# Two interleaved pivot chains become one chain on 128 partitions

**Trace summary.** One profiled execution on the slowest core, in us unless ns is written; L12 is line 12 of the kernel. 1 busy time (PEld: TensorE's weight loads), 2 busy tenths in 40 slices (PEclk: granted clock), 3 DMA queues, 4 the chain that ended last, 5 costly groups with the idle time before them and its releaser, 6 DMA issues.

```text
span 225.9 us, 4855 instructions; the slowest of 8 cores (220.8 to 225.9 us)
## 1 busy us (share of the span) xinstructions
PE 195.8 (87%) x1533; PEld 123.2 (55%) x1533; DVE 153.9 (68%) x799; ACT 131.0 (58%) x362; POOL 69.2 (31%) x160
## 2 busy tenths in 40 slices
PE   1929997999994999899999899969989999878990
PEld 0915775677471544365666657725333433767870
DVE  0694698567985957568878729998787541686921
ACT  2731675977999439943536224882858889304500
POOL 2771165000076904130011104234444454060000
PEclk9985799569996555555555999997999999999997
DMA  2999999969599898611003000000000000000001
GB/s 29 220 257 283 217 235 264 198 80 245 112 247 93 29 96 94 82 18 23 3 1 20 0 3 0 1 3 0 0 3 3 1 4 6 0 0 3 0 27 32
DMA packets 9125, 16.57 MB, mean 73 GB/s; under 512 B 2110, under 2 KB 6887, under 8 KB 8808
## 3 DMA queue, kind: packets, MB, share of 16 engines
q1 hardware_dynamic: 7592, 13.48, 28.1%
q0 software_dynamic: 1504, 2.73, 10.0%
HBM read 12.43 MB, written 0.29 MB: 56 GB/s over the span
## 4 chain that ended last, share of the span: by engine, by line
PE 46%; DVE 13%; DMA 12%; ACT 12%; issue 8%; SPq 4%; POOL 2%; POOLq 0%; ACTq 0%; DVEq 0%
DMA bf<-in_b_fold 12%; PE ps L1211 6%; PE ps L1458 5%; PE ps L1312 5%; PE ps L1602 3%; PE ps L1594 3%; PE ps L1444 2%; PE ps L1257 2%; ACT a_prob L1016 2%; SPq L377 2%; PE ps L1432 2%; PE ps L1232 1%; PE ps L1384 1%; PE ps L1383 1%; PE ps L1188 1%
## 5 line engine op out<-in xcount | busy, mean ns | idle before, releaser
L1312 PE MATMUL ps<-ident 128*128 128x128 f32 x258 | 42.1, 317 | 0.0
L1312 PEld LDWEIGHTS ps<-ident 128*128 128x128 f32 x258 | 36.6, 221 | 5.3 <-issue 4.6
L1016 ACT ACTIVATE a_prob<-ps 128x1024 f32<-128x1024 f32 x32 | 31.4, 1027 | 10.8 <-PE ps L1444 10.8
L1458 PE MATMUL ps<-a_prob,a_x 128*32 128x256 f32 x256 | 20.9, 401 | 1.0 <-POOL a_x L652 0.8
L1211 PE MATMUL ps<-a_wh,a_x 128*128 128x288 f16 x72 | 21.7, 367 | 0.0
L718 ACT ACTIVATE inv_root<-z_rcp 64x1 f32<-64x1 f32 x64 | 12.5, 196 | 11.4 <-DVE z_rcp L1645 10.9
L725 ACT ACTIVATE r_rows<-z_blk,inv_root 64x9 f32<-64x9 f32 (+3 forms) x64 | 18.2, 288 | 0.0
L729 ACT ACTIVATE a<-ps 128x288 f32<-128x288 f32 (+7 forms) x28 | 10.5, 387 | 8.3 <-PE ps L1214 5.6
L1444 PE MATMUL ps<-a_mod 64*128 64x256 f16 x128 | 14.1, 277 | 0.8 <-DVE a_mod L1956 0.6
L1664 DVE SCALAR_TENSOR_TENSOR z_blk<-z_prod,z_rcp,z_blk 64x63 f32<-64x63 f32 (+6 forms) x56 | 13.9, 248 | 0.9
L1717 DVE SCALAR_TENSOR_TENSOR m_blk<-m_prod,m_rcp,m_blk 64x64 f32<-64x64 f32 (+6 forms) x56 | 14.1, 252 | 0.4
(11 more groups left out here) (335 smaller groups left out, 459.3 us busy)
## 6 DMA issues: line engine op xcount, KB each, us to landing
a_prob<-in_W_fold SPq DMA_DIRECT2D x1, 2304.0 KB, 26.4
a_mod<-in_w_mod SPq DMA_DIRECT2D x1, 1944.0 KB, 11.9
a_prob<-in_w SPq DMA_DIRECT2D x1, 1296.0 KB, 8.6
a_x<-in_x_own SPq DMA_DIRECT2D x1, 1152.0 KB, 32.3
a_mod<-in_w SPq DMA_DIRECT2D x1, 1152.0 KB, 14.5
a_x<-in_x_t SPq DMA_DIRECT2D x1, 1024.0 KB, 14.1
a_w<-in_w_qkv SPq DMA_DIRECT2D x1, 864.0 KB
a_w<-a_prob POOLq DMA_DIRECT2D x3, 216.0 KB, 3.7
```

The lines of the kernel that those rows point to most:

```text
L1016: act.activation(prob[:, n % SLOTS, :], ps[:, slot:slot + 2, :].rearrange("p a q -> p (a q)"), ACT.Exp, scale=HD ** -0.5).then_inc(exp_don ...
L1312: pe.matmul(ps[:, bank, 0:P128], ident[:, :], ident[:, :], start=True, stop=True)
L1458: mm = pe.matmul(ps[32 * h:32 * h + 32, 4 + u // 2, OWN * (u % 2):OWN * (u % 2) + OWN], v_op[:, t, HG * u + h, :], prob[:, n % SLOTS, at:a ...
```

**Timings so far.**

- time, median of 3 runs: 229.77 us (228.4 to 229.82)
- profiled execution, slowest core: span 225.9 us
- spans of the cores: 220.8 to 225.9 us
- PE busy: 195.8 us, 87%
- idle matmuls, L1312: 258, 42.1 us
- DVE busy: 153.9 us, 68%, 799 instructions
- ACT busy: 131.0 us, 58%, 362 instructions
- POOL busy: 69.2 us, 31%
- ACT L718 and L725, the 64 roots and the 64 scaled rows: 12.5 + 18.2 us

**Reference program.**

```python
U, _ = jnp.linalg.qr(P)                  # P is 288 x 64
R = expm(A)                              # A: skew, 64 x 64, from silu(cond) @ W.T + b
z = einsum('btn,nd->btd', x, U)
x = x + einsum('btd,nd->btn', z @ R - z, U)
mod = silu(c) @ w_mod + b_mod            # six shifts, scales and gates of 288
xn = _ln(x) * (1 + sc_msa) + sh_msa      # then attention, 16 heads of 18 over 1024 tokens
q, k = _ln(q, g_q), _ln(k, g_k)
x = x + g_msa * (softmax(q k^T * HD ** -0.5) v @ w_proj + b_proj)
x = x + g_mlp * (gelu((_ln(x) * (1 + sc_mlp) + sh_mlp) @ w1 + b1) @ w2 + b2)
```

**Modification.** Z lies on partitions 0 to 63 and M on 64 to 127, M one block (8 pivots) behind, so that one VectorE instruction serves a pivot of both. A pivot is five instructions, each on what the one before it left: sign, signed row, reciprocal, product, subtract (three in step 0, where there is only Z). There are nine steps of a block each, and one trip between two steps. The trip adds the change of the next block to columns replicated ahead of it, by an outer product on VectorE. ScalarE takes the roots of eight pivots in one instruction, and the scaled rows go to the other 64 partitions through TensorE. The idle matmuls between the pivots are gone (`CHAIN_IDLE` is zero); work beside the chain is issued in whole pieces ahead of a trip. The token means are summed by 40 matmuls. The weights `w_mod` are loaded in two parts, and loads are in another order. The splits of `w_proj`, `w1` and `w2` move behind the chain, to ScalarE, VectorE and GpSimd; `prob` has 4 slots for 8 and `k_op` and `q_op` have other arenas.

The core of the diff (in the functions of VectorE only the new side is shown):

```diff
-SLOTS = 8
+SLOTS = 4
...
-CHAIN_IDLE = ((7, 0, 1, 5, 3, 1, 2), (4, 14, 2, 1, 3, 1, 3), (4, 10, 0, 1, 3, 0, 0), (0, 10, 0, 4, 0, 0, 1)) + ((0, 0, 0, 0, 0, 0, 0),) * 4
-IDLE_BANKS = (5, 5, 5, 7) + (3,) * 4
+CHAIN_IDLE = ((0, 0),) * 9
...
+        rows_acc, cols_acc = ps[:, 0, 0:D + BLK], ps[:, 0, D + BLK:2 * (D + BLK)]
+        Z, AT = rows_acc[0:D, 0:D], cols_acc[0:D, 0:D]
+        M, N = rows_acc[D:P128, BLK:], cols_acc[D:P128, BLK:]
+        rep = ps[:, 2, 0:BLK * BLK]
+        turn_a, turn_s, turn_g = ps[0:BLK, 1, 0:3 * D], ps[0:BLK, 5, 0:2 * D], ps[0:BLK, 4, 0:2 * BLK]
+        r_moved = ps[D:P128, 4, P128:P128 + BLK * (BLK + 1)]
...
+            def whole_w2(m):
+                ms = slice(3 * m, 3 * m + 3)
+                if m == 0:
+                    pool.wait_ge(w2_loaded, 16)
+                pool.tensor_scalar(w2_sb[:, ms, :], w2_sb[:, ms, :], SCALE, None, ALU.mult).then_inc(w2_scaled, 1)
...
+                act.activation(blk[sides(u), here, BLK, 0:BLK], rows_acc[sides(u), cols], ACT.Copy)
+                both = ps[0:D, 0, 0:2 * (D + BLK)].rearrange("p (s c) -> p s c", s=2)[:, :, cols]
+                act.activation(blk[0:D, here, 0:BLK, BLK:BLK + 2].rearrange("p a s -> p s a"), both, ACT.Copy).then_inc(own_ok, 1)
...
+            for u in range(STEPS):
+                beside_elimination(u)
+                if u < BLOCKS:
+                    roots(u)
+                    keep_rows(u)
+                    if u < BLOCKS - 1:
+                        keep_factors(u)
+                    keep_roots(u)
+                    if u < BLOCKS - 1:
+                        own(u + 1)
+            for t in (6, 7):
+                token_sums(t)
...
+                pe.matmul(turn_a[:, 0:P128], blk[:, here, 0:BLK, BLK], ident, start=True, stop=True)
+                pe.matmul(turn_a[:, P128:], blk[0:D, here, 0:BLK, BLK + 1], eye, start=True, stop=True).then_inc(a_turned, 1)
...
+                    pe.matmul(turn_g.rearrange("p (s a) -> p s a", s=2), scaled[side, :], both, start=True, stop=True).then_inc(g_turned, 1)
+                    pe.matmul(turn_s, scaled[side, :], ident[side, :], start=True, stop=True).then_inc(s_turned, 1)
...
+                pe.wait_ge(outer_ok, u + 1)
+                for half, side in enumerate((slice(0, D), slice(D, P128))):
+                    if (half == 0 and u < BLOCKS - 1) or (half == 1 and u > 0):
+                        mm = pe.matmul(rep[side], neg_ones[:, :], outer[:, half, :, :], start=False, stop=True, skip_group_check=True)
+                mm.then_inc(repped, 1)
+            def update_next(u):
+                pe.wait_ge(s_kept, u + 1)
+                here, other = slice(BLK * (u + 1), BLK * (u + 2)), slice(D + BLK * u, D + BLK * (u + 1))
+                if u > 0:
+                    pe.matmul(cols_acc[D:P128, here], a_rows[:, D:2 * D], s_rows[:, other], start=False, stop=False, skip_group_check=True)
+                    pe.matmul(rows_acc[D:P128, here], s_rows[:, D:2 * D], a_rows[:, other], start=False, stop=False,
+                              skip_group_check=True).then_inc(m_updated, 1)
+                pe.matmul(Z[:, here], s_rows[:, 0:D], a_rows[:, here], start=False, stop=False, skip_group_check=True)
+                pe.matmul(AT[:, here], a_rows[:, 2 * D:3 * D], s_rows[:, here], start=False, stop=False,
+                          skip_group_check=True).then_inc(z_updated, 1)
...
+            def ahead_of_old(u):
+                if u == 0:
                     basis_means()
+                elif u == 1:
+                    modulation(0, MOD_FIRST)
+                elif u == 3:
                     weight_sums()
+                elif u == 4:
+                    for part in range(4):
+                        angles(part)
+                elif u == 5:
+                    modulation(1, MOD_LATER)
+                    coordinates(0)
+                elif u == 6:
+                    expm_round(1)
+                    coordinates(1)
+                elif u == 7:
+                    expm_round(5)
+                    basis_weights(1)
+                    basis_column()
+                    expm_round(6)
+                elif u == 8:
+                    expm_round(9)
+                    fill(A0_PASSES * 2)
+                    expm_round(10)
+                    fill(A0_PASSES * 2)
+                    expm_round(11)
+                    fill(A0_PASSES * 2)
+            def behind_old(u):
+                if u == 1:
+                    modulation_columns(0)
+                elif u == 3:
                     shifted_bias()
+                elif u == 5:
+                    lower_half()
+                    modulation_columns(1)
+                    skew_matrix()
+                    basis_weights(0)
+                    expm_round(0)
+                elif u == 6:
+                    expm_round(2)
+                    token_means()
+                    expm_round(3)
+                    pe.wait_ge(mrow_step, 2)
+                    expm_round(4)
+                elif u == 7:
+                    expm_round(7)
+                    fill(A0_PASSES * A0_BESIDE[0])
+                    expm_round(8)
+            replicate_old(0)
+            for u in range(STEPS):
+                if 0 < u < BLOCKS:
+                    update_rest(u - 1)
+                keep_clock(CHAIN_IDLE[u][0], 5)
+                ahead_of_old(u)
+                if u < BLOCKS:
+                    replicate_old(u + 1)
+                keep_clock(CHAIN_IDLE[u][1], 5)
+                behind_old(u)
+                if u < BLOCKS:
+                    turn_rows(u)
+                    turn_factors(u)
+                    move_roots(u)
+                    replicate_change(u)
+                    if u < BLOCKS - 1:
+                        update_next(u)
+            turn_basis()
...
+            def pivot_sign(u, k):
+                at = BLK * u + k
+                ready(u, k)
+                dve.tensor_scalar(sgn[sides(u), at:at + 1].bitcast(I32), blk[sides(u), u % Z_SLOTS, k, k:k + 1].bitcast(I32),
+                                  SIGN_BIT, ONE_BITS, ALU.bitwise_and, ALU.bitwise_or).then_inc(sgn_ok, 1)
+            def signed_row(u, k):
+                at, end = BLK * u + k, BLK + 1 if u < BLOCKS else BLK
+                here = blk[sides(u), u % Z_SLOTS, k, k:end]
+                dve.wait_ge(sgn_ok, signed(u) + k + 1)
                 if k == 0:
+                    dve.wait_ge(r_kept_ok, u)
+                    if u < BLOCKS:
+                        dve.wait_ge(own_ok, u + 1)
+                dve.scalar_tensor_tensor(out=here, in0=here, scalar=sgn[sides(u), at:at + 1], in1=r_kept[sides(u), k, k:end],
+                                         op0=ALU.mult, op1=ALU.add).then_inc(row_ok, 1)
+            def reciprocal(u, k):
+                at = BLK * u + k
+                if u > 0:
+                    dve.wait_ge(row_ok, signed(u) + k + 1)
+                else:
+                    ready(u, k)
+                dve.reciprocal(rcp[sides(u), at:at + 1], blk[sides(u), u % Z_SLOTS, k, k:k + 1]).then_inc(rcp_ok, 1)
+            def product(u, k):
+                here = blk[sides(u), u % Z_SLOTS, :, :]
+                rows, cols = (BLK + 1, BLK + 2) if u < BLOCKS else (BLK, BLK)
+                n, m, parts = rows - 1 - k, cols - 1 - k, here.shape[0]
+                if k == 0 and u < BLOCKS:
+                    dve.wait_ge(own_ok, u + 1)
+                dve.tensor_tensor(prod[sides(u), 0:n, 0:m], here[:, k + 1:rows, k:k + 1].broadcast_to([parts, n, m]),
+                                  here[:, k:k + 1, k + 1:cols].broadcast_to([parts, n, m]), ALU.mult).then_inc(prod_ok, 1)
+            def subtract(u, k):
+                at = BLK * u + k
+                rows, cols = (BLK + 1, BLK + 2) if u < BLOCKS else (BLK, BLK)
+                rest = blk[sides(u), u % Z_SLOTS, k + 1:rows, k + 1:cols]
+                dve.wait_ge(prod_ok, (BLK - 1) * u + k + 1)
+                dve.scalar_tensor_tensor(out=rest, in0=prod[sides(u), 0:rows - 1 - k, 0:cols - 1 - k], scalar=rcp[sides(u), at:at + 1], in1=rest,
+                                         op0=ALU.mult, op1=ALU.subtract, reverse1=True).then_inc(sub_ok, 1)
+            def factors(u):
+                side, cols = sides(u), slice(BLK * u, BLK * u + BLK)
+                dve.wait_ge(rcp_ok, BLK * u + BLK)
+                dve.tensor_tensor(scaled[side, :], blk[side, u % Z_SLOTS, BLK, 0:BLK], rcp[side, cols], ALU.mult).then_inc(factor_ok, 1)
...
+            spread(0)
+            load(0)
+            for u in range(STEPS):
+                for k in range(BLK):
+                    if u > 0:
+                        pivot_sign(u, k)
+                    if u == BLOCKS and k == BLK - 1:
+                        break
+                    if u > 0:
+                        signed_row(u, k)
+                    reciprocal(u, k)
+                    if k < BLK - 1:
+                        product(u, k)
+                        subtract(u, k)
```

(138 more changed lines are left out.)

764 lines of the change are left out of this document (270 added, 494 removed).

**After the run.** New time over old: 1.092, so slower.

The changed kernel takes 250.2 us (median of 4; 249.65 to 251.97) against 229.8 us (228.4 to 231.36). The ratio is 1.092, with a 95% interval of 1.084 to 1.100: it is slower by 20.4 us.

What follows compares the result with a forecast made beforehand. Until 128.9 us the two pivot chains and, late, TensorE's work beside them were taken as the bound; 97 us follow. 229.8 less 7 for the chain plus 2 for splits gave about 225 us, range 212 to 236.

Steps and rivals of the forecast that it cites:

- Behind the chain, splits of weights give back 1 to 2 us: Behind the chain: weight splits on ScalarE, VectorE and GpSimd were to cost 1 to 2 us of the gain.
- The chain ends near 122 us: End of the pivot chain: with steps 5 to 8 at 15 us each, it was to come 7 us earlier.
- The pivots: On VectorE: 0.78 us plus 0.19 us for a dependent sign instruction, 0.97 us each, 7.3 us a step.
- the trip: Between two steps: two TensorE passes, roots, copies and outer product, not overlapped; 4 us, eight times, 32 us.
- The terms given for the chain alone: Pivot chain without TensorE's limit: 63 us of steps, 32 of trips, 5 of other VectorE work; end near 108 us.
- Late steps: Steps 5 to 8 of the chain: TensorE's work must fit ahead of the trips; 15 us each instead of 11.
- Removing the idle matmuls saves little: Early steps of the chain: they are VectorE's and now run at the lower clock, so little is saved.
- TensorE takes most of that gain back: Late in the chain: TensorE's work at half the clock moves the chain's end from near 108 to near 122 us.
- The way to the other side that was named: Serial trips: in-order TensorE and ScalarE queues at half clock, giving about 236 us; slower by over 1% had chance 0.30.
- the 97 us behind the chain: All that follows the basis signs, ready at 128.9 us; only 1 to 2 us for splits was added there.

**Why the prediction was wrong.**

**The main cause.** The kernel became slower by 20.4 us because work and transfers were moved along with the chain, and not because of the stacked chain. With the splitting of w1, w_proj and w2 left out it took 235.8 us for 250.2 us, so the moved splits cost 14.4 us where they now stand. With only the order of transfers changed (the angles ahead of the row broadcasts, and the broadcasts behind the low half of x) it took 239.1 us, so that order cost 11.1 us. With both edits it took 224.6 us: the two account for 25.6 us, more than the whole loss. The kernel before did the splits too, beside its chains, so 14.4 us is an upper bound of what moving them cost.

**"Behind the chain, splits of weights give back 1 to 2 us": the step that failed most.** The forecast was that they cost 1 to 2 us. Measured: 14.4 us, and all that lies behind the chain took 22.7 us more. The forecast had no term for where each split stands in its engine's order. Three places matter. On GpSimd three instructions (8.9 us) stood ahead of a small copy that TensorE's turn of the attention output needs; with that copy put first the time fell by 4.1 us, and then VectorE's own 7.8 us of splits set the turn. From the last exponential to the turn it was 1.8 us before, 8.2 after, 1.8 again without the splits. The 8.2 us of waiting had a second price: the turn then ran at a granted clock of 0.50 (1.2 GHz), its 16 matmuls at 421 ns each, for 275 ns at 1.00 (2.4 GHz) before and without the splits. On ScalarE 4.3 us of conversions lie between the basis and the first exponential; at a granted clock of 1.00 they cost 3.0 us there (26.9 against 23.9 us). In the MLP GpSimd's three splits of w2 (from 221.2 us, 5.6 us) run beside VectorE's split of the normalised rows: its instruction took 1.95 us, and 0.43 us without them or just behind them. TensorE's matmuls of w1, which waited for it, began at a granted clock of 0.50 and took 9.6 us for 7.1. The Trainium skill, page "SBUF — State Buffer", section "Who interferes with whom", states that a VectorE instruction with two SBUF inputs contends with a GpSimd instruction that reads SBUF. The trace agrees: both of VectorE's inputs are in SBUF, GpSimd's subtraction reads it, and the instruction took 1.95 us beside it.

**"The chain ends near 122 us": wrong by a term that the sum didn't have.** It ended at 129.7 us, as late as before. The pivots were priced at 0.97 us (measured 1.1 at the largest shapes), the trip at 4 us (3.1) and an early step at 11.3 us (10.2 to 12.2 in three of them, 14.1 in the first that has both matrices): these were near. The terms given for the chain alone (63, 32 and 5 us) add up to 100 us and not to the 108 it was said to end at; the 8 us not named are about the time of the first load (7.2 us). Late steps were priced at 15 us; steps 6 and 7 took 15.3 and 13.8, step 5 took 29.9. The difference is a transfer: the three row broadcasts went out ahead of the angles and beside the low half of x, and TensorE stood for 12.4 us. The angles, 8 KB, landed 16.2 us behind the start of their issue, and were in use 1.9 us behind it when they went ahead of the broadcasts. The Trainium skill, page "DMA: Bandwidth & Descriptors", section "Queues, rings and completion order", states that a transfer engine takes the descriptors of a ring in their order; the trace agrees, with these two numbers. With the order changed steps 5 to 8 took 13.9, 12.6, 17.2 and 11.8 us, and the chain ended at 118.4 us (113.3 to 118.5 over the eight cores), so the forecast of the chain itself was near and on the cautious side. The diff showed the new order of SyncE's transfers, and no term of the sum came from it.

**"Removing the idle matmuls saves little" held, but not by its reason.** With 20 of them put back into each of the first four steps the time was 253.4 us, no difference that can be told. The early steps were said to run at the lower clock without them, and that was wrong: up to 50 us the granted clock was 1.00 (2.4 GHz). With them put back step 5 began at 67.6 us, for 61.7 to 63.2 in four kernels without them, so they take time in the chain.

**"TensorE takes most of that gain back" held in part.** Steps 5 and 6 took 13.9 and 12.6 us with no stall, at a granted clock of 0.59 to 0.84, where steps 2 to 4 took 10.2 to 12.2.

**The way to the other side that was named (serial trips of 6 us, late steps of 18 us, 236 us) was not the one that came.** A trip took 3.1 us; the loss was a stall in one step and what lay behind the chain.

**A term put at nothing: TensorE's work and clock behind the chain.** The forecast carried the 97 us behind the chain over as they were. From the basis to the first exponential it was 20.0 to 20.1 us before on the eight cores, and 26.9 to 30.2 us on the cores of the changed kernel: 26.9 at a granted clock of 1.00 (2.4 GHz), 30.2 at 0.83, in part at the lower level (1.2 GHz). Without splits it was 24.0 us at 1.00 and 28.6 at 0.82. So of the 10.1 us that the slowest core lost there, 2.9 are the splits, 3.3 the clock, and 3.9 neither. What else differs there is the work: without splits and at a clock of 1.00 TensorE was busy for 20.8 us and ScalarE for 13.5 us, where they had 19.0 and 11.3 before, as 63 matmuls of the input projections stand behind the basis for 48, and sums for the token means do too. That this work is the 3.9 us is an inference; no run took it out.

**Open.** Why the clock is down in this stage on some cores and not on others wasn't settled. Nor was it measured what the splits cost in the old kernel beside its chains, so 224.6 us without them can't be set against 229.8 us with them as the worth of stacking. The end of the chain with the transfers in order, 118.4 against 129.5 us, isn't that worth either, as the old chain had the splits beside it: with only ScalarE's conversions put back there the basis came 7.1 us later. Whether a stacked chain with all the old work beside it gains is not shown.

**What to carry to other kernels.**

When a change rewrites a chain and also moves the work beside it, price the moved work by its place in each engine's order: ask what the next instruction behind it releases, and not how busy the engine is. Read a new order of transfers like a new order of instructions: a tile of 8 KB behind a slow broadcast can hold up everything. And a gain from a shorter chain can be hidden by what was moved with it, so look at each boundary between stages, on every core, before judging the idea.

**What the runs showed of the hardware.**

- A broadcast of one SBUF row of 1,152 bytes to 128 partitions is slow. While three such transfers ran, the transfer engines were busy for 0.84 of the time and moved 32 GB/s, and a transfer of 64 KB from another queue (the last part of the low half of x) landed 23.3 us behind its issue, for 6.1 us when it went ahead of them. Between 10 and 40 us loads moved 224 to 272 GB/s at a share of 1.02 to 1.04.
- GpSimd's scaling of w2, with one input (128x864 f32), took 3.0 us in the mean, and its subtraction with two inputs of the same size 1.9 us. The first ran while VectorE split w1, the second beside shorter instructions of VectorE.
- The cores of one execution of one program can have different granted clocks in the same stage: in the changed kernel 1.00 on one core (26.9 us) and 0.83 on three others (30.2 us).
- After 8.2 us in which TensorE had almost nothing to do (busy for 1.5 us), its 16 matmuls of the turn took 421 ns each at a granted clock of 0.50, for 275 ns at 1.00 before.
- One boundary differs between cores: the basis was copied at 126.1 to 134.1 us over the eight cores of the changed kernel. Differences between two boundaries behind it agreed much better (34.0, 34.1 and 34.4 us from the turn to the end, in the kernel before and in the two without splits).
